# A fused attention and mixture-of-experts layer: two expert loads and one bias broadcast issued earlier

**Profiler page.** The page is one execution under the profiler, slowest core; times in us unless marked ns, Lnnn a source line. Parts: engine busy times, 40 slices in busy tenths (PEclk is TensorE's granted clock), DMA queues, the critical chain, the costliest instruction groups (busy, mean ns, idle before and its releaser), DMA issues.

```text
span 1229.1 us, 17645 instructions; the slowest of 8 cores (1206.7 to 1229.1 us)
## 1 busy us (share of the span) xinstructions
PE 1084.5 (88%) x5963; PEld 550.3 (45%) x5963; DVE 401.5 (33%) x862; ACT 304.5 (25%) x360; POOL 235.0 (19%) x290
## 2 busy tenths in 40 slices
PE   1899999999999999999899993777999599699792
PEld 1444444444444444444344442444655355355461
DVE  5465323223844444531036666211100000100023
ACT  4566424442000000121134431222311111211220
POOL 2000110000111010001000001344333333433441
PEclk9999999999999999999999996788999799899896
DMA  9998999999999999999979997899499989998996
GB/s 236 249 245 172 132 127 146 128 121 150 136 123 143 121 143 124 135 171 148 128 229 212 231 191 260 288 188 222 153 262 244 330 196 241 303 230 228 320 337 237
DMA packets 59313, 245.21 MB, mean 200 GB/s; under 512 B 11658, under 2 KB 22093, under 8 KB 50400
## 3 DMA queue, kind: packets, MB, share of 16 engines
q0 software_dynamic: 30272, 131.85, 66.3%
q1 hardware_dynamic: 24928, 75.53, 19.1%
q10 hardware_dynamic: 4032, 36.70, 9.1%
HBM read 358.24 MB, written 83.62 MB: 360 GB/s over the span
## 4 chain that ended last, share of the span: by engine, by line
PE 60%; DMA 25%; issue 4%; another core or an unknown queue 3%; DVE 3%; ACT 3%; POOL 1%; DVEq 1%; SPq 0%; ACTq 0%; POOLq 0%
PE ps L336 41%; DMA yd<-stg,dst 16%; PE ps L384 7%; PE ps L503 6%; DMA wr<-w_q 3%; DMA xs<-x_all 3%; DMA ring<-e_wb 2%; PE ptr L466 2%; PE ptr L503 1%; ACT stg L675 1%; DMA bo<-b_o 1%; PE ptr L398 1%; DMA xg<-x2d,idx 1%; DMA fin<-yd 1%
## 5 line engine op out<-in xcount | busy, mean ns | idle before, releaser
L336 PE MATMUL ps<-xlnT,wr 128*128 128x512 bf16 x2560 | 558.9, 380 | 14.0 <-ACT xlnT L550 7.6
L336 PEld LDWEIGHTS ps<-xlnT,wr 128*128 128x128 bf16 x2560 | 250.3, 98 | 317.8 <-issue 22.4
L503 PE MATMUL ps<-ring,xg 128*128 x1264 | 243.2, 347 | 16.6 <-DMA ring<-e_w,wid 7.9
L503 PEld LDWEIGHTS ps<-ring,xg 128*128 128x128 bf16 x1264 | 125.9, 100 | 117.6 <-issue 31.5
L1232 POOL DMA_INDIRECT yd<-stg,dst x115 | 119.0, 1034 | 252.2 <-ACT stg L675 225.7
L384 PE MATMUL ps<-wo,yT 128*128 128x512 bf16 x512 | 113.4, 379 | 1.3 <-ACT yT L621 1.3
L675 ACT ACTIVATE stg<-ps,gs 128x416 f32<-128x416 f32 (+1 forms) x79 | 46.9, 601 | 177.9 <-DMA yd<-stg,dst 130.7
L1087 DVE TENSOR_TENSOR xc<-xc,y 128x832 f32<-128x832 f32 x10 | 10.3, 1025 | 242.5 <-DMA y<-yd 211.0
L503 PE MATMUL ptr<-ring,xg 128*128 x384 | 73.7, 347 | 17.4 <-DMA ring<-e_w,wid 17.4
L805 DVE SCALAR_TENSOR_TENSOR pb<-ps,bcol,kT 128x512 bf16<-128x512 f32 x64 | 47.9, 750 | 110.6 <-PE ps L336 110.6
L384 PEld LDWEIGHTS ps<-wo,yT 128*128 128x128 bf16 x512 | 48.7, 98 | 57.3 <-issue 1.7
(11 more groups left out here) (180 smaller groups left out, 699.3 us busy)
## 6 DMA issues: line engine op xcount, KB each, us to landing
e_wb<-e_w POOLq DMA_DIRECT2D x36, 832.0 KB, 39.5
ring<-e_wb ACTq DMA_DIRECT2D x16, 1664.0 KB, 9.8
xs<-x_all SPq DMA_DIRECT2D x16, 1024.0 KB, 13.6
y<-yd SPq DMA_DIRECT2D x20, 416.0 KB
wr<-w_k POOLq DMA_DIRECT2D x16, 512.0 KB, 37.6
wr<-w_v POOLq DMA_DIRECT2D x16, 512.0 KB, 29.2
wo<-w_o POOLq DMA_DIRECT2D x4, 2048.0 KB, 63.1
wr<-w_q POOLq DMA_DIRECT2D x16, 512.0 KB, 19.4
```

The lines of the kernel that those rows point to most:

```text
L336: mm = te.matmul(ps[:, :], self.wr[w_buf(seq)][:, dc, :], xh[:, dc, lo:lo + CH], start=(dc == 0), stop=(dc == ND - 1))
L503: te.matmul(ps[:, 0:W], self.xg[j][:, dc * 128:(dc + 1) * 128], self.ring[:, bass.ds(v - self.RB, W * 2)].bitcast(BF16), start=(dc == 0), ...
```

**Starting point.**

| | us |
|---|---|
| median of 3 runs | 1232.8 |
| lowest and highest run | 1232.19, 1242.79 |
| profiled execution, span of the slowest core | 1229.1 |
| span of the fastest core | 1206.7 |
| TensorE busy in that span | 1084.5 (88%) |
| share of the chain that ended last: TensorE, DMA | 60%, 25% |
| of it `wr<-w_q`, `ring<-e_wb`, `bo<-b_o`, `xg<-x2d,idx` | 3%, 2%, 1%, 1% |

**Reference program.**

```python
# layer norm, then linear attention with a residual, then layer norm and a top-2 mixture of 8 experts
h = layernorm(x)                                # x: [4, 2048, 2048] f32
Q, K, V = split(h @ W_in.T + b_in)              # W_in: [6144, 2048]
Q, K = rope(Q), rope(K)                         # on the first 1024 features
A = sum(K / norm(K) * V, axis=tokens)           # one vector per batch row
x = x + (h + (A * Q) @ W_out.T + b_out)         # stage O; b_out is b_o in the kernel
h2 = layernorm(x)
gates = softmax of the top 2 of h2 @ gate_w.T   # the router
x = x + sum_e gates[:, e] * (h2 @ expert_w[e] + expert_b[e])
```

**Modification.** ScalarE issues the loads of experts 4 and 5 of chunk 0 inside its loop over O's tiles, ahead of its work on the last tile: after 30 and 31 groups of O, where it issued them after all 32 and after its last copy of the transposes. The sync engine issues the broadcast of b_o as soon as the eight rotations of Q are done, where it issued it after Q's last group, behind the first tile of x.

```diff
@@ act
         residual(0)
         residual(1)
+        def load_bf16(c, e):
+            s.wait_ge(self.d_pc[e], 32 * (c + 1))
+            s.dma_start(out=self.wbuf(buf(e), c), in_=self.e_wb[c][NE - 1 - e]).then_inc(self.d_first[e], 16)
+
         for t in range(NTO):
+            if t == NTO - 1:
+                s.wait_ge(S("mm"), G_O + 30)
+                load_bf16(0, 4)
+                s.wait_ge(S("mm"), G_O + 31)
+                load_bf16(0, 5)
             s.wait_ge(S("stat2"), t + 1)
@@ act
         s.wait_ge(S("mm"), G_E)
-        def load_bf16(c, e):
-            s.wait_ge(self.d_pc[e], 32 * (c + 1))
-            s.dma_start(out=self.wbuf(buf(e), c), in_=self.e_wb[c][NE - 1 - e]).then_inc(self.d_first[e], 16)
-
-        load_bf16(0, 4)
-        load_bf16(0, 5)
         load_bf16(0, 6)
@@ sp
+        s.wait_ge(S("qr"), 8)
+        s.dma_start(out=self.bo[:, :], in_=self.b_o.partition_broadcast(128)).then_inc(self.d_bo, 16)
         s.wait_ge(S("mm"), G_O)
-        s.wait_ge(S("qr"), 8)
@@ sp
         for t in range(4):
             x_in(t)
-            if t == 0:
-                s.dma_start(out=self.bo[:, :], in_=self.b_o.partition_broadcast(128)).then_inc(self.d_bo, 16)
```

**Predicted.** The prediction took DMA to bound the Q stage and the wait for the first gather after O, with TensorE nearly gapless in O. Sum: 1232.8 + 3 - 1.4 - 5 = 1229.4, say 1229.5 us; range 1223 to 1237 us.

**After the run.** Run time went up by 1.0%.

With the change the kernel takes 1248.76 us, the median of 20 runs, against 1232.84 us before in as many. The ratio is 1.0102, 95% interval 1.008 to 1.0124: slower by about 12.6 us. The forecast was 1229.5 us, range 1223 to 1237.

What follows compares the result with a forecast made beforehand.

Steps and rivals of the forecast that it cites:

- The Q stage is bound by DMA: Q stage: DMA is the limit, not TensorE; b_o's 1 MB, an estimated 3.3 us, delays Q's end by 3 us.
- One reading in it: Q stage, 600 to 610 us: TensorE busy 5.96 us of 10 because w_q's last tile takes 19.45 us to land.
- Early b_o ends TensorE's 1.44 us wait for O's first transposes: Start of O: b_o's broadcast held VectorE's first x+b_o and so the first transposes; moving it gains about 1.4 us.
- The loads of experts 4 and 5 fill a hole in the DMA: After O: 3.4 MB of early loads fill idle DMA, so the gathers land sooner: at most 6.6 us, counted as 5.
- The loads are issued 10 to 14 us earlier: End of O: expert 4 and 5 loads, 3.4 MB, an estimated 10.7 us at 317 GB/s, are issued that much earlier.
- The strongest way to the slower side: Early loads delay last x1 and x2d stores, losing the 5 us; b_o costs 5: 1236.4 us. Over 1% slower: 0.03.

**Why the kernel became slower, where a small gain was forecast.**

The main cause: both halves of the change put traffic of no urgency beside transfers that the path waits for. b_o's 1 MB in the full Q stage makes O start 3.8 us later, and the early expert loads hold up the last stores, so that the gathers are issued 5.0 us later. With b_o moved alone the kernel took 1.0056 times the time before (1.001 to 1.0103), with the loads alone 1.0012 (0.997 to 1.0055), with both 1.0102. The loads' slowdown is thus not shown by the slowest core. The mean span of the 8 cores, less noisy, shows it: each half alone gives +4.4 us, and both together +8.8 us in a repeat. In the first set both together gave some 17 us, and half of that stays unexplained (see the end of this section).

1. *The Q stage is bound by DMA; b_o's 1 MB there takes an estimated 3.3 us and delays Q's end by 3 us.* Right, a little small. On core 5 the broadcast took 14.8% of the 16 engines' time over 22 us, 3.3 us (q1 in the second block below: packets, MB, share of the engines), and the start of O moved by 3.8 us, by 7.4 us with the broadcast done twice. TensorE's own waits for w_q near the end of Q rose from 5.1 to 7.7 and 10.1 us on the mean core. One reading in it was wrong: TensorE's idle time from 600 to 610 us was 4.04 us of waiting for the tile ahead of the last one; for the last tile, the one with the 19.45 us, it waited 0.46 us (core 5 of the kernel before, timeline):

```profile
605.46 8.73 PE L336 MATMUL ps<-xlnT,wr 128*128 128x512 bf16 x32 [4.04 <-DMA wr<-w_q]
614.65 7.07 PE L336 MATMUL ps<-xlnT,wr 128*128 128x512 bf16 x32 [0.46 <-DMA wr<-w_q]
```

The queues of the changed kernel on core 5 from 560 to 582 us:

```profile
q0 software_dynamic: 529, 3.13, 87.1%
q1 hardware_dynamic: 144, 1.05, 14.8%
```

2. *Early b_o ends TensorE's 1.44 us wait for O's first transposes.* Right that the wait goes, less in size. Before, four of 8 cores had it, 1.44 to 2.33 us, which is 1.0 us on the mean core; after, one core has it, 0.38 us. O was 122.3, 122.3, 122.7 and 123.4 us long in four kernels with b_o early and 123.0 to 123.3 in three with it late: some 0.5 us came back.

3. *The loads of experts 4 and 5 fill a hole in the DMA, and what fills it comes off the gathers' landing, 5 us, because the router's chain does not wait for these loads.* This step failed. The router's chain does not wait for the loads, but GpSimd waits for the last stores of x1a, x1b and x2d before it gathers, and on two of 8 cores the last tile's normalisation waited for an older store of x2d. The forecast took the hole (a DMA share of 0.50 from 740 to 750 us, 1.06 with the change) for free time and did not ask whose transfers run up to it and through it. The stores do: on core 5 the landing times of x1a and x2d went from 4.6 and 5.8 us to 20.7 and 24.7. The bytes of the queues show the swap (MB, mean of 8 cores, by us from the end of O):

| | stores −5 to 5 | 5 to 15 | 15 to 25 | loads −5 to 5 |
|---|---|---|---|---|
| before | 1.92 | 0.52 | 0.00 | 0.00 |
| loads alone | 1.06 | 0.60 | 1.11 | 2.06 |
| after | 1.06 | 0.80 | 1.55 | 1.82 |

The stores were done 15 us after O and are now done at 25. With the loads alone the gathers are issued 5.0 us later, and the first is transposed 3.5 us sooner after its issue, now that the loads are out of its way; it is 1.3 us later in all, where 5 us of gain were counted. That net is near the noise of one execution: the same stretch, 28.5 us here and 28.7 with the loads on GpSimd's queue, read 25.8 to 27.2 in three kernels with the loads in their old place, so 1 to 3 us. A gain there showed only with the stores on time: with the last casts moved earlier as well, that stretch took 23.8 us against 27.2, and the casts' new place cost O 10 us.

4. *The loads are issued 10 to 14 us earlier.* Roughly so: ScalarE issued them 7.1 and 3.7 us before the end of O, where it was 5.8 us after for the first of them, so some 9.5 to 13 us; that changed nothing of the result.

5. *The strongest way to the slower side: the early loads hold up the stores, and b_o costs 5 us, 1236.4 us.* The mechanism was named and was the one that happened. Its price was left at "no gain", where the runs show a small loss; as the hold-up was worked out from no row, the range ended at 1237. Even the measured terms do not reach the time: 1232.8 + 3.8 - 0.5 + 1.3 = 1237.4 us, where the ratio makes it 1245.4.

The Trainium skill, "DMA: Bandwidth & Descriptors" (Queues, rings and completion order), has each DMA engine take turns between the queues that have work for it, a packet at a time. By that a store gets its turns beside a bulk load and no more than those. The trace is in line with it, though it does not show the single turns: from 735 to 765 us core 5's stores took 46.9% of the engines' time and the loads 54.5%, and the stores' landing time rose more than fourfold.

What stays open is about half of the slowdown. The changed kernel's mean core span was 1235.5 us over 17 executions of the first set, some 17 us above the 1218 to 1219 us of the kernel before in the later sessions, but 1227.8 us, +8.8, over 7 executions of the repeat; yet the slowest core rose by much the same in both, 12.6 and 11.7 us. In the first profile the mean core span is 15.2 us above before's: 1.6 us of it came before the rotations' end, where neither half acts yet, 4.9 from there to the start of O, 0.1 in O, 4.3 up to the first transposed gather and 4.4 behind it. In the repeat's profile that last part was 446.1 us long against 446.9 before, so it is not shown to belong to the change. With the loads alone, too, only 1.3 of the 4.4 us are found ahead of the first transposed gather. No run shows where the rest arises.

**What to carry to other kernels.**

Before filling a hole in the DMA, list the transfers in flight at its edges and who waits for them: a load moved earlier takes its share of the engines from every transfer there, and a store on the path to a later gather is as urgent as a load. In a stage that is bound by DMA, expect an extra transfer to cost about its engine time, however far it is from its use: here 1 MB took 3.3 us of the engines and moved the next stage by 3.8 us, 2 MB by 7.4. When only the slowest of several cores is the metric, the mean span and the stages of all cores show effects of 4 us that the metric does not part.

**What the runs showed of the hardware.**

- Which queue the loads sat in made no difference: on GpSimd's queue in place of ScalarE's they held the stores up as much, 8.6 against 8.4 us from the router's index matmul to the first gather.
- A store of 512 KB that landed in 5.8 us (median of two) took 24.7 us (median of two) beside the two early loads, 3.4 MB, and 37.2 us on one core, where GpSimd's queue still moved 1.32 MB of casts from 735 to 765 us.
- Late in Q, with casts and w_q tiles on GpSimd's queue, a DMA share of 0.99 to 1.01 went with 134 to 140 GB/s, against 305 GB/s with loads and stores at 1.06. A full share there says little of the bytes moved.
